# Routing weights spread over the partitions and multiplied into the activations, with one accumulation per half over all experts

### What is the reference?

```python
def expert(x, w1, b1, w3, b3, w2, b2):
    h = silu((x @ w1 + b1) * (x @ w3 + b3))            # 128 -> 176
    return h @ w2 + b2                                 # 176 -> 128
scores = softmax(xf @ gate_w.T)
_, idx = top_k(scores + gate_b, 2)
rw = zeros(T, 8); rw[t, idx] = scores[t, idx]          # weights of the two best
h  = silu((einsum('td,edh->teh', xf, w1) + b1) * (einsum('td,edh->teh', xf, w3) + b3))
oe = einsum('teh,ehd->ted', h, w2) + b2
y  = einsum('te,ted->td', rw, oe) + expert(xf, sw1, sb1, sw3, sb3, sw2, sb2)
out = x + y
```

### Which lines change?

The routing weights are copied into four groups of 32 partitions by the transpose, spread by twelve products of 32 rows each so that every hidden unit's partition has its expert's weight for every token (`rwb`), and brought to SBUF by ScalarE in six evictions of 512 columns. GpSimd multiplies them with `hu`; the silu's last step on VectorE then takes the weighted product. The shared expert's last chunk has no weight. With the weights in the hidden values, all experts of a half (128 tokens) add up in one PSUM accumulation: b2, then 13 products of 128 columns. Both halves (`FIRST`, then `LAST`) stand behind all chunks; the first waits pair by pair for the hidden values. VectorE adds the residual once per half. GpSimd adds the two remainder rows of W2 together earlier (`w2_rest`). Chunks take a ring of four banks and four `ha` buffers in place of two.

```diff
+LATE = [("route", 0), ("rank", 0), ("chunk", 0), ("rank", 1)] + [("chunk", n) for n in range(1, 5)] + [("turn_rw", 0), ("chunk", 5), ("spread_rw", 0)]
+LATE += [("keep_rw", 0), ("tanh", 0), ("chunk", 6), ("keep_rw", 1), ("scale_rw", 0), ("chunk", 7), ("keep_rw", 2), ("scale_rw", 1), ("chunk", 8),
+         ("keep_rw", 3), ("scale_rw", 2), ("hidden", 0), ("chunk", 9), ("spread_rw", 1), ("tanh", 1), ("scale_rw", 3), ("chunk", 10), ("keep_rw", 4), ("keep_rw", 5),
+         ("hidden", 1), ("chunk", 11), ("tanh", 2), ("scale_rw", 4), ("chunk", 12), ("tanh", 3), ("scale_rw", 5), ("hidden", 2), ("tanh", 4), ("hidden", 3), ("tanh", 5), ("tanh", 6),
+         ("hidden", 4), ("hidden", 5), ("hidden", 6), ("join", FIRST), ("join", LAST)]
...
# ScalarE
+                elif name == "tanh":
+                    act.wait_ge(u_ready, min(2 * n + 2, NCH))
+                    act.activation(pair(ht, n), pair(hu, n), ACT.Tanh).then_inc(tanh_ready, 1)
...
+                elif name == "keep_rw":
+                    act.wait_ge(rwb_ps, n // 4 + 1)
+                    if n < 4:
+                        act.activation(late[:, n:n + 5:4], bank[4 + n].rearrange("p (t s) -> p t s", t=2), copy).then_inc(rwb_kept, 1)
+                    else:
+                        at = n % 2 * 2
+                        act.activation(rwb[:, 8 + at:10 + at], view(spread, at * 2 * S, [[2 * S, 2], [1, S]]), copy).then_inc(rwb_kept, 1)
...
# GpSimd
+                elif name == "scale_rw":
+                    pool.wait_ge(u_ready, 2 * n + 2)
+                    pool.wait_ge(rwb_kept, SPREAD_KEPT[n])
+                    g.tensor_tensor(pair(rwb, n), pair(rwb, n), pair(hu, n), ALU.mult).then_inc(rw_scaled, 1)
...
# VectorE
+                elif name == "hidden":
+                    dve.wait_ge(tanh_ready, n + 1)
+                    dve.wait_ge(rw_scaled, min(n + 1, NW // 2))
+                    v.scalar_tensor_tensor(pair(hu, n), pair(ht, n), 1.0, pair(rwb if 2 * n < NW else hu, n), ALU.add, ALU.mult).then_inc(hid_ready, 1)
                 elif name == "join":
...
-                                v.scalar_tensor_tensor(xo[:, c], src[:, (c * 2 + e % 2) * E:(c * 2 + e % 2 + 1) * E], rw[:, c, e:e + 1],
-                                                       (xo if e else x3)[:, c], ALU.mult, ALU.add).then_inc(eo_acc, 1)
...
+                    dve.wait_ge(eo_ps, nth(n))
+                    v.tensor_tensor(xo[:, n], late_bank("join", n)[:, 0:E], x3[:, n], ALU.add).then_inc(eo_acc, 1)
...
# TensorE
+                elif name == "spread_rw":
+                    pe.wait_ge(rwT_ready, 1)
+                    if n:
+                        pe.wait_ge(rwb_kept, 4)
...
+                    for t in range(8) if n == 0 else range(8, NW):
+                        rows, q = t % 4 * KB, IN_TURN[t]
+                        a = mm(spread_place(t), view(row_in_four, q, [[0, P]], rows, KB) if q < NE else rem_rows[rows:rows + KB, q - NX],
+                               rwT[rows:rows + KB, :], start=True, stop=True, tile_position=(rows, 0))
+                    a.then_inc(rwb_ps, 1)
                 elif name == "join":
...
+                    dst = late_bank("join", n)[:, 0:E]
+                    if n == FIRST:
+                        pe.wait_ge(rwb_kept, 6)
...
+                    mm(dst, chunk(rwT[0:NX], n), b2s[:], start=True, stop=False)
+                    for t in range(NCH):
+                        if n == FIRST and t % 2 == 0:
+                            pe.wait_ge(hid_ready, t // 2 + 1)
+                        q = IN_TURN[t]
+                        a = mm(dst, chunk(hu[:, t], n), wc("W2main", q * E, (q + 1) * E) if q < NX else chunk(w2_rest, q - NX),
+                               start=False, stop=t == NCH - 1)
                     a.then_inc(eo_ps, 1)
```

More of the change, by code:

```diff
@@ L67 @@
 HPAIRS = (NCH + 1) // 2
+NW = NCH - 1
+RING = 4
+SPREAD_KEPT = (2, 4, 4, 4, 5, 6)
 IN_TURN = [x for k in range(NP) for x in (2 * k, 2 * k + 1, NX + k)] + [NE]
@@ L261, in build @@
         rank = sb("rank", P, C, NE)
-        rw = sb("rw", P, C, NX)
-        rwT = sb("rwT", NX, S)
-        ha = sb("ha", P, 2, S)
+        rw = sb("rw", P, C, 4, KB)
+        rwT = sb("rwT", P, S)
+        rem_rows = sb("rem_rows", P, NR, P)
+        late = pT[:].rearrange("p i c q -> p (i c q)").rearrange("p (n s) -> p n s", s=S)
+        rwb, ht = late[:, 0:NW], late[:, NW:NW + NCH]
+        w2_rest = late[:, NW + NCH:NW + NCH + NR * E // S].rearrange("p n s -> p (n s)")
+        ha = late[:, S // QI - RING:]
         hu = sb("hu", P, NCH, S)
-        ht = sb("ht", P, 2, S)
         xo = sb("xo", P, C, E)
@@ L324, in build @@
         rwT_ps, rwT_ready = sem("rwT_ps"), sem("rwT_ready")
+        rem_ready, rwb_ps, rwb_kept, rw_scaled = sem("rem_ready"), sem("rwb_ps"), sem("rwb_kept"), sem("rw_scaled")
         ab_ps, a_ready, u_ready, tanh_ready, hid_ready = sem("ab_ps"), sem("a_ready"), sem("u_ready"), sem("tanh_ready"), sem("hid_ready")
@@ L335, in late_bank, with spread_place, pair @@
         def late_bank(name, n):
[L336 to L341, removed]
+            return {"route": bank[5], "chunk": bank[n % RING], "turn_rw": bank[4], "join": bank[6 + (n == LAST)]}[name]
+        def spread_place(t):
+            return bank[4 + t % 4][:, t // 4 % 2 * S:(t // 4 % 2 + 1) * S]
+        def pair(buffer, k, skipped=0):
+            return buffer[:, 2 * k - skipped:min(2 * k + 2, NCH) - skipped]
         def expert_place(e, c):
@@ L420, in _ @@
             for c in range(C):
-                sp.wait_ge(eo_acc, C * NE + c + 1)
-                sp.dma_start(out[0, c * P:(c + 1) * P], xo[:, c]).then_inc(stored, 16)
+                n = (FIRST, LAST)[c]
+                sp.wait_ge(eo_acc, c + 1)
+                sp.dma_start(out[0, n * P:(n + 1) * P], xo[:, n]).then_inc(stored, 16)
             sp.wait_ge(stored, 16 * C)
@@ L531, in rest @@
                 elif name == "chunk":
[L532 to L542, removed]
-                elif name == "turn_rw":
-                    evict(rwT_ps, 1, rwT_ready, late_bank("turn_rw", 0)[0:NX, 0:S], rwT[:])
+                    act.wait_ge(ab_ps, n + 1)
+                    act.wait_ge(*held_back(u_ready, n + 1 - RING))
+                    act.activation(ha[:, n % RING], late_bank("chunk", n)[:, 0:S], idn, scale=0.5,
+                                   bias=wc("b1", IN_TURN[n], IN_TURN[n] + 1)).then_inc(a_ready, 1)
+                elif name == "tanh":
+                    act.wait_ge(u_ready, min(2 * n + 2, NCH))
+                    act.activation(pair(ht, n), pair(hu, n), ACT.Tanh).then_inc(tanh_ready, 1)
+                elif name == "turn_rw":
+                    evict(rwT_ps, 1, rwT_ready, late_bank("turn_rw", 0)[:, 0:S], rwT[:])
+                elif name == "keep_rw":
[5 more added lines that the diff above has]
+                        act.activation(rwb[:, 8 + at:10 + at], view(spread, at * 2 * S, [[2 * S, 2], [1, S]]), copy).then_inc(rwb_kept, 1)
             act.wait_ge(idle_set, 1)
@@ L590, in piece @@
                     a.then_inc(v_off_ready, 1)
+                elif name == "relative" and n == 0:
+                    pool.wait_ge(pick_ready, 2)
+                    half = P // 8 * 3
+                    g.tensor_copy(view(rem_rows, 0, [[P, NR], [half, 2], [1, half]]), view(row_in_four, 0, [[2, NR], [1, 2], [0, half]]))
+                    g.tensor_copy(view(rem_rows, 2 * half, [[P, NR], [1, P - 2 * half]]), view(row_in_four, NE, [[0, NR], [0, P - 2 * half]])).then_inc(rem_ready, 1)
                 elif name == "premix" and n == 2:
@@ L640, in rest @@
                     g.tensor_tensor(rs_c[:], ve_c[:, 0], expo[:, 0:C], ALU.pow).then_inc(rstd_c, 1)
+                elif name == "sum3":
+                    pool.wait_ge(qk3_ready, 1)
+                    pool.wait_ge(w_in1, 16)
+                    at = W_AT["W2rem"][0]
+                    g.tensor_tensor(w2_rest.rearrange("p (n e) -> p n e", e=E), view(w, at, [[2 * E, NR], [1, E]]), view(w, at + E, [[2 * E, NR], [1, E]]),
+                                    ALU.add).then_inc(rem_ready, 1)
+                    pool.wait_ge(rem_ready, 2)
+                    g.tensor_tensor(w2_rest[:, 0:NSH * E], w2_rest[:, 0:NSH * E], view(w, at + NE * E, [[1, NSH * E]]), ALU.add).then_inc(rem_ready, 1)
+                elif name == "scale_rw":
+                    pool.wait_ge(u_ready, 2 * n + 2)
+                    pool.wait_ge(rwb_kept, SPREAD_KEPT[n])
+                    g.tensor_tensor(pair(rwb, n), pair(rwb, n), pair(hu, n), ALU.mult).then_inc(rw_scaled, 1)
                 elif name == "norm4":
@@ L953, in rest @@
                     v.tensor_tensor(sc[:], lgt, view(smx, 0, [[1, C], [0, NE]]), ALU.subtract).then_inc(r_steps, 1)
-                elif name == "rank":
+                elif name == "rank" and n == 0:
                     dve.wait_ge(r_exp, 1)
@@ L963, in rest @@
                     v.tensor_tensor(bi[:], sc[:], rbc("gate_b", C), ALU.add).then_inc(sc_steps, 1)
+                elif name == "rank":
```

(52 more changed lines are left out.)

### What does the profiler show before the change?

One profiled execution on the slowest core, in us unless ns is written; L12 is line 12 of the kernel. 1 busy time (PEld: TensorE's weight loads), 2 busy tenths in 40 slices (PEclk: granted clock), 3 DMA queues, 4 the chain that ended last, 5 costly groups with the idle time before them and its releaser, 6 DMA issues.

```text
span 124.5 us, 2658 instructions; the slowest of 8 cores (122.0 to 124.5 us)
## 1 busy us (share of the span) xinstructions
PE 112.2 (90%) x1074; PEld 84.6 (68%) x1074; DVE 70.3 (57%) x188; ACT 49.1 (39%) x121; POOL 28.9 (23%) x48
## 2 busy tenths in 40 slices
PE   5999969999999999899999797879888799999991
PEld 2565846777767875588688496658455687789880
DVE  0530895465571836892999239641044288597851
ACT  4027079788886023010110225027911135853400
POOL 6209995000000001793084043300000200000000
PEclk9999999999999999999999999999999999999998
DMA  3366499971000000000000000000000000000001
GB/s 54 71 91 192 179 320 304 314 314 56 11 0 0 5 5 0 0 0 5 0 0 0 0 0 0 5 0 0 0 0 0 0 5 0 0 3 0 0 0 42
DMA packets 1485, 6.15 MB, mean 49 GB/s; under 512 B 185, under 2 KB 962, under 8 KB 1346
## 3 DMA queue, kind: packets, MB, share of 16 engines
q1 hardware_dynamic: 1250, 5.80, 15.8%
q10 hardware_dynamic: 224, 0.19, 0.6%
HBM read 5.86 MB, written 0.13 MB: 48 GB/s over the span
## 4 chain that ended last, share of the span: by engine, by line
PE 52%; DVE 18%; issue 17%; ACT 5%; POOL 3%; DMA 2%; POOLq 1%; DVEq 0%; ACTq 0%
PE spread L1123 5%; PE bank L1102 5%; PE bank L1362 4%; PE spread L1142 4%; PE bank L1206 3%; PE bank L1337 2%; DMA xin<-x_in_dram 2%; PE bank L1339 2%; PE spread L1034 2%; PE bank L1312 2%; DVE at L853 2%; DVE prod L399 2%; DVE lg L824 2%; PE bank L1313 2%; ACT pm L474 2%
## 5 line engine op out<-in xcount | busy, mean ns | idle before, releaser
L1362 PE MATMUL bank<-idle 128*128 128x256 f32 (+3 forms) x92 | 25.1, 401 | 3.6 <-POOL idle L554 1.3
L1362 PEld LDWEIGHTS bank<-idle 128*128 128x128 f32 x92 | 15.6, 207 | 12.5 <-issue 2.4
L748 DVE TENSOR_REDUCE nmx<-bank 128x2 f32<-128x512 f32 x16 | 10.3, 686 | 7.8 <-PE bank L1110 7.8
L474 ACT ACTIVATE pm<-bank,nmx 128x256 f32<-128x256 f32 x32 | 12.6, 487 | 3.4 <-DVE nmx L748 3.4
L1123 PE MATMUL spread<-w,pm 128*128 128x128 f32 x64 | 9.1, 280 | 1.5 <-ACT pm L474 1.4
L480 ACT ACTIVATE pT<-spread 128x512 f32<-128x512 f32 x16 | 8.9, 595 | 3.3 <-PE spread L1123 3.0
L1102 PE MATMUL bank<-kT,qbd 64*64 64x256 f32 x128 | 9.6, 388 | 0.0
L1123 PEld LDWEIGHTS spread<-w,pm 128*128 128x128 f32 x64 | 6.9, 140 | 2.6 <-ACT pm L474 2.2
L597 POOL TENSOR_TENSOR rs_b<-ve_b,expo 128x1 f32<-128x1 f32 x2 | 1.1, 570 | 29.3 <-DVE ve_b L794 28.8
L1110 PEld LDWEIGHTS bank<-tkw,qr 64*64 64x64 f32 x128 | 5.0, 133 | 1.9
L1142 PE MATMUL spread<-pT,tv 128*64 128x128 f32 x64 | 5.9, 286 | 0.0
(11 more groups left out here) (273 smaller groups left out, 226.1 us busy)
## 6 DMA issues: line engine op xcount, KB each, us to landing
w<-wpack_dram SPq DMA_DIRECT2D x1, 3944.0 KB, 17.1
tv<-rel_v_rows_dram SPq DMA_DIRECT2D x1, 736.0 KB, 7.3
r<-rpack_dram SPq DMA_DIRECT2D x1, 264.0 KB, 7.5
w<-wpack_dram SPq DMA_DIRECT2D x1, 263.0 KB, 5.5
r<-rpack_dram SPq DMA_DIRECT2D x1, 136.0 KB, 5.9
out_dram<-xo SPq DMA_DIRECT2D x2, 64.0 KB, 1.6
w<-wpack_dram SPq DMA_DIRECT2D x1, 125.0 KB, 3.6
w<-wpack_dram ACTq DMA_DIRECT2D x1, 125.0 KB, 4.6
```

The costliest lines, as they stand in the source:

```text
L474: a = act.activation(pm[:, s % 2, c, j], score_banks[s % 2][c][:, j * S:(j + 1) * S], exp, bias=nmx[:, i:i + 1])
L748: v.tensor_reduce(nmx[:, i:i + 2], score_banks[n % 2][c][:].rearrange("p (j k) -> p j k", j=2), AX_X, ALU.max, negate=True).then_inc(max_r ...
L1362: mm(bank_[:, 0:cols], idle[:, 0:P], idle[:, 0:cols], start=True, stop=True)
```

### What were the times without the change?

| | before |
|---|---|
| time, median of 3 runs | 126.92 us (126.79 to 127.36) |
| profiled execution's own time | 126.58 us |
| its span, slowest core (all cores) | 124.5 us (122.0 to 124.5) |
| TensorE busy, whole span | 112.2 us (90%) |
| VectorE, ScalarE, GpSimd busy | 70.3, 49.1, 28.9 us |
| score products of 64 rows and 256 columns (L1102) | 128 instructions, 388 ns each, 9.6 us busy |
| granted TensorE clock, 80 to 121 us | 1.00 in every stretch |
| TensorE busy, 100 to 121 us | 20.75 of 21 us |
| GpSimd busy, 97 to 121 us | 0.33 us |

### What was expected?

TensorE, busy almost without a gap, was taken as the bound. Last chunk at 112.7 us, ScalarE to 113.1, VectorE to 116.5, sums to 120.0 instead of 121.67: 1.7 us saved, less 0.2 for waits; 125.4 us, range 124.4 to 126.9.

### What happened to the run time?

Slower: a run takes 3.6% more time than it did.

The changed kernel takes 131.63 us (median of 6 runs, 130.79 to 131.76), against 127.0 us for the kernel before beside it: 1.036 times as long, 95% interval 1.034 to 1.039. It is slower by 4.6 us, where 1.5 us less was forecast.

A forecast was written before the change was run, and what follows sets the result against it.

The forecast's parts named there:

- GpSimd's six multiplies fit into its idle time.: Multiplies of spread weights with activations: claimed to fit where GpSimd stands idle; no time was given for them.
- 3.4 us: End of kernel: second half's 14 products plus the first half's last one, after VectorE's tail, ending at 120.0 us.
- The last chunk.: ScalarE, counted from the first spread at 106.0 us, reaches the last chunk at about 113.1 us, just behind TensorE.
- The strongest way to slower: ScalarE does not reach those pitches.: Evictions 0.60, tanh 0.63, chunks 0.46 us; last chunk's bias and VectorE's tail slip 1.8 us: 127.2 us; slower 0.11.
- Net about 1.8 us less: TensorE's work: joins costing 9.5 us go; new sums of 6.2 us and spreading products of about 1.5 us come.

The follow-up runs named there:

- the first trace: First profiled execution of the changed kernel, unaltered, against the kernel before: 131.63 us, 1.036 times as long.
- in the second: Trace of the changed kernel run once more, unaltered, beside the one with gaps filled: 131.37 us, 1.032 times the kernel before.

### Why was the prediction wrong?

The main cause: GpSimd's six multiplies hold up VectorE's last silu steps (two of the last five took 1.37 and 1.75 us in place of 0.68 us), and the gaps that this leaves in TensorE's work cost TensorE half its clock in the sums that end the kernel. The first was worth 1.8 us on a core at full clock (the stretch from the transposed activations to the last addition is 25.3 us with the multiplies and 23.5 us without them), the second up to 3.1 us on the cores where the clock fell (28.4 us instead of 25.3), which set the time. With the gaps filled by idle products alone, the kernel took 128.58 us in place of 131.37 us.

- *The step that failed: "GpSimd's six multiplies fit into its idle time."* The forecast gave them no cost. They fit by the sum of busy time, but not by order. They took 1.27 us each undisturbed and 1.48 us in the mean. Five of them run back to back from the fourth eviction of the spread weights on and end at 118.29 us on the slowest core, 2.5 us after VectorE could begin the last five steps. VectorE does not wait for their results (the step that takes the last one starts 1.07 us after it is there); it is slowed by running beside them. With the multiplies kept but on data of their own, a step of 0.68 us lasted 1.43 us beside a multiply whose result it did not need. The five steps took 4.6 us instead of the 3.0 us forecast (five at 0.60 us). The Trainium skill, page "SBUF — State Buffer", section "Who interferes with whom", says that a VectorE instruction with two inputs in SBUF and a GpSimd instruction that reads SBUF share a read port, and that the later one waits until the earlier is through. The trace agrees: those steps end 0.54 to 0.55 us after the multiply, whatever their own start.
- *"3.4 us" for the rest of the sums, at 0.22 us a product.* It was 4.2 us at a clock of 1.00 and 7.3 us on the slowest core. Even at 1.00 the second sum took 3.5 us where 14 products at 0.22 us make 3.1 us; its product with b2 alone cost 0.41 us, as it had in the kernel before. On the slowest core TensorE had been busy for 1.66 of 4 us, and from about 120 us was granted 0.50, so that a product took 0.42 us. The prediction counted no clock, although it left TensorE waiting on VectorE at the end. Filled with five products on idle data, the same waits did not cost the clock on any core. Why four cores kept 1.00 through the same waits in the first trace is not shown.
- *The last chunk.* ScalarE was to reach it 14.6 us after it brought in the transposed activations; it did so 15.6 us after, and VectorE began its five last steps 16.5 us after instead of the 15.1 us that the forecast's sum gives: 1.4 us late. That is the same with the multiplies left out, so GpSimd has no part in it. The first spread even began 0.9 us sooner than forecast (6.6 us after the transposed activations, not 7.5 us), which hid part of the delay: from there to the last chunk ScalarE took 9.0 us, not 7.1 us. The forecast added up ScalarE's work alone, but ScalarE stood idle for 0.63 us until the first spread was done and for 1.06 us until the chunk behind the second spread, which itself had waited for ScalarE's fourth eviction; a different order was not tried.
- *"The strongest way to slower: ScalarE does not reach those pitches."* It did reach them: an eviction, a tanh and a chunk followed each other at 0.49, 0.54 and 0.37 us. The rival named the right stretch with the wrong mechanism. From the transposed activations to TensorE's last product the forecast has 21.5 us (0.2 us for waits not counted) and the slowest core took 28.4 us. Of these 6.9 us, 1.4 us are the delay of the last chunk, 1.6 us the longer silu steps, 0.8 us the sums at full clock and 3.1 us the clock.
- *"Net about 1.8 us less" work for TensorE.* Its busy time in the stretch fell by only 0.3 us at full clock (22.5 to 22.2 us): the spreading products did overlap, but took 1.1 and 0.7 us where 1.5 us together was forecast, and the sums cost more than 0.22 us a product. Without multiplies the stretch is 23.5 us, 0.1 us longer than before: even then nothing is gained. A reading of the order, not tested apart, is that the evictions, the silu steps and a second sum that nothing else can overlap take back what was saved.

### What carries over to other kernels?

Work taken off TensorE helps only if what replaces it is not put in a row at the end: before, the joins had run between the chunks, with most silu steps hidden behind them; after, the first sum could not end, nor the second start, before the last silu step was done. Before work is given to an idle engine, count it from the moment when its last input is there, and ask what it shares with the engine that waits for it. Where a chain of other engines feeds the last products, price them at half the clock, or keep TensorE busy in the gaps.

### What did the runs show of the hardware?

- VectorE steps with two inputs in SBUF and GpSimd multiplies ran in turn even with no data between them: 1.21 and 1.43 us instead of 0.68 us. The multiplies, 1.27 us alone, took 1.61 to 1.74 us where VectorE's step had come first. VectorE's chunk products, with one tensor input in PSUM, stayed at 0.48 us beside the multiplies.
- The same GpSimd multiply of 512 columns took 1.27 us with two different operands and 1.04 us with the same operand twice.
- TensorE's granted clock also stood at 0.81, beside 1.00 and 0.50: for the last 20 to 25 us, on two to eight cores of a run, and not in every trace of a kernel. VectorE then waited 3.87 us for the second sum instead of 3.22 us. The Trainium skill, page "TensorE: Matmul & The Clock Gate", section "Part 1: The HAM clock gate (the "warmup" mystery)", tells of a limiter that takes a whole die to 13/16 of the clock; 13/16 is 0.8125, which agrees with the 0.81 of the windows. The whole die did not go together here: with the multiplies left out, cores 2 and 3 were at 0.81 while cores 0 and 1 of the same die stayed at 1.00.
- One wait of 1.42 us in the first sum, with the multiplies on their own data, left the clock at 1.00 on the two cores that had it; behind waits of 1.37 and 0.96 us close together it fell on four of eight cores and stayed on four in the first trace, and fell on five of six in the second.
